# Attention rows: another order of transposes, projections and copies on three engines

### What is the reference?

```python
zn = _layer_norm(z, ln_gamma, ln_beta)
q, k, v, g = (proj(Wq), proj(Wk), proj(Wv), proj(Wg))      # 4 heads of 32, N = 256
scores = jnp.einsum('bijhc,bikhc->bihjk', q, k) / np.sqrt(C)
scores = scores + bias[:, None]
attn = jax.nn.softmax(scores, axis=-1)
o = jnp.einsum('bihjk,bikhc->bijhc', attn, v)
o = jax.nn.sigmoid(g) * o
return o.reshape(B, N, N, N_HEAD * C) @ Wout
```

### Which lines change?

TensorE now transposes the second head right after the first, ahead of the projections of gates and values. ScalarE stores queries and keys after the second head's exponentials instead of ahead of them, and takes the gate after the fourth head's exponentials. VectorE does the residual at the end of its step, after the second head's copy and the copy of the values. The copy of the values no longer waits for the gate; the gate waits for the values, and the next queries and keys wait for the gate.

```diff
@@ TensorE, project_qk
                 if u >= 1:
-                    pe.wait_ge(v_ready, r)
+                    pe.wait_ge(g_ready, r)
@@ TensorE, step
                     sums(i - 1, u - 1)
                 if here:
                     transposes(i, u, 0)
+                    transposes(i, u, 1)
                 if before(i, N - AHEAD):
                     project_gv(i + AHEAD, u + AHEAD)
-                if here:
-                    transposes(i, u, 1)
                 if u >= 1:
                     output(i - 1, u - 1)
@@ VectorE, value
                 dve.wait_ge(gv_done, r + 1)
-                dve.wait_ge(g_ready, r + 1)
@@ VectorE, step
                     bias_max(i, u, 3)
-                if u >= 1:
-                    residual(i - 1, u - 1)
                 if here:
                     copy_pt(i, u, 1)
                 if before(i, N - AHEAD):
                     value(i + AHEAD, u + AHEAD)
+                if u >= 1:
+                    residual(i - 1, u - 1)
@@ ScalarE, gate
-                act.wait_ge(gv_done, r + 1)
+                act.wait_ge(v_ready, r + 1)
@@ ScalarE, step
                     exponentials(i, u, 0)
+                    exponentials(i, u, 1)
                 if before(i, N - AHEAD):
                     keep_qk(i + AHEAD, u + AHEAD)
                 if here:
-                    exponentials(i, u, 1)
                     copy_pt(i, u, 0)
                     exponentials(i, u, 2)
+                    exponentials(i, u, 3)
                 if before(i, N - AHEAD):
                     gate(i + AHEAD, u + AHEAD)
-                if here:
-                    exponentials(i, u, 3)
```

### What did one profiled run look like?

The page is one execution under the profiler, slowest core; times in us unless marked ns, Lnnn a source line. Parts: engine busy times, 40 slices in busy tenths (PEclk is TensorE's granted clock), DMA queues, the critical chain, the costliest instruction groups (busy, mean ns, idle before and its releaser), DMA issues. The chain is left out here.

```text
span 3747.4 us, 98846 instructions
## 1 busy us (share of the span) xinstructions
PE 2958.4 (79%) x28695; PEld 2540.6 (68%) x28695; DVE 2568.4 (69%) x8195; ACT 2211.7 (59%) x5951; POOL 1845.7 (49%) x1899
## 2 busy tenths in 40 slices
PE   0176667999999999999999999307999898935565
PEld 0166666777777777777777777206999898934555
DVE  6899996888888888888888888485555454511222
ACT  0133333888888888888888888303555455522222
POOL 0377774445555555444444445226667565303444
PEclk9999999999999999999999999758999899968899
DMA  7444442333333333333333333328475848366654
GB/s 286 149 148 144 143 138 85 72 78 78 78 78 77 78 78 78 78 78 78 78 78 78 78 78 78 102 55 149 126 186 128 157 132 165 89 228 248 249 190 187
DMA packets 660340, 457.26 MB, mean 122 GB/s; under 512 B 312231, under 2 KB 591034, under 8 KB 652843
## 3 DMA queue, kind: packets, MB, share of 16 engines
q1 hardware_dynamic: 644062, 354.44, 37.2%
q10 hardware_dynamic: 16128, 100.67, 7.0%
HBM read 271.28 MB, written 170.15 MB: 118 GB/s over the span
## 5 line engine op out<-in xcount | busy, mean ns | idle before, releaser
L826 ACT ACTIVATE at_p<-at_p,at_top 128x256 f32<-128x256 f32 x2048 | 1016.3, 500 | 13.6 <-DVE at_top L740 3.1
L1173 PE MATMUL cv_cp<-cv_tk,cv_xc 128*128 128x96 f16 (+1 forms) x4608 | 691.4, 259 | 98.6 <-DMA cv_xl<-cv_xc 70.7
L740 DVE CUSTOM_DVE_ANT_0 at_p<-at_s,nbias 128x256 f32<-128x256 f32 x2048 | 759.7, 418 | 1.6 <-PE at_s L648 1.2
L1173 PE MATMUL cv_cp<-cv_tk,cv_xl 128*128 128x36 f16 (+1 forms) x4608 | 622.5, 220 | 9.7 <-issue 9.7
L1173 PEld LDWEIGHTS cv_cp<-cv_tk,cv_xc 128*128 128x128 f16 x4608 | 549.3, 157 | 105.2 <-issue 104.1
L662 PE MATMUL at_ptp<-ident,at_p 128*128 128x128 f32 x4096 | 587.2, 276 | 2.3 <-ACT at_p L826 2.3
L866 POOL TENSOR_TENSOR at_rb<-at_rec,half 128x256 f32<-128x256 f32 x256 | 158.0, 617 | 861.9 <-DVE at_rec L755 861.9
L1173 PEld LDWEIGHTS cv_cp<-cv_tk,cv_xl 128*128 128x128 f16 x4608 | 564.8, 154 | 9.3 <-issue 6.3
L662 PEld LDWEIGHTS at_ptp<-ident,at_p 128*128 128x128 f32 x4096 | 458.7, 141 | 88.5 <-issue 84.2
L834 ACT ACTIVATE at_pt<-at_ptp 128x512 f32<-128x512 f32 x512 | 305.8, 597 | 187.6 <-PE at_ptp L662 152.4
L1149 POOL TENSOR_TENSOR cv_raw<-cv_raw,mean 128x1024 f32<-128x1024 f32 x80 | 240.6, 3007 | 345.6 <-DMA cv_raw<-x_halo 345.6
(11 more groups left out here) (148 smaller groups left out, 6197.1 us busy)
## 6 DMA issues: line engine op xcount, KB each, us to landing
cv_raw<-x_halo SPq DMA_DIRECT2D x80, 512.0 KB, 7.1
st_x<-in_x_dram SPq DMA_DIRECT2D x8, 4096.0 KB, 12.1
no_x<-in_x_dram SPq DMA_DIRECT2D x512, 64.0 KB
zn_transposed<-no_z ACTq DMA_DIRECT2D x64, 512.0 KB, 3.2
at_znt<-zn_transposed SPq DMA_DIRECT2D x256, 128.0 KB, 2.2
at_x<-in_x_dram SPq DMA_DIRECT2D x512, 64.0 KB
x_rows<-at_x SPq DMA_DIRECT2D x512, 64.0 KB
x_halo<-at_x SPq DMA_DIRECT2D x512, 64.0 KB
```

Of the source, the lines that this page charges most:

```text
L740: last = dve.tensor_tensor_reduce(out=probs[u % 2][:, h, j, :], in0=s_ps[h][:, j, :], in1=b["nbias"][:, j, h, :], scale=1.0, scalar=3.0e38 ...
L826: last = act.activation(row, row, ACT.Exp, scale=-1.0, bias=top[u % 2][:, j, h:h + 1], accum_out=tot[u % 2][:, j, h:h + 1])
L1173: last = nc.tensor.matmul(to, blocks, taps, start=last is None, stop=(high == 1 and arow == 2 and side == 1))
```

### What were the times without the change?

| what | us |
|---|---|
| median of 3 runs (lowest, highest) | 3747.33 (3736.34, 3752.86) |
| profiled execution: own time, span | 3749.25, 3747.4 |
| busy over the span: TensorE, VectorE, ScalarE | 2958.4, 2568.4, 2211.7 |
| busy in the 300 us from 1000: TensorE, VectorE, ScalarE | 294.54, 251.07, 264.93 |
| granted TensorE clock in those 300 us | 1.00 |
| value copies on VectorE in the 1200 us from 800 | 179 (one a row: 6.7 us a row) |
| second weights' matmuls of the queries and keys start (same row as below) | 1407.89 |
| one head's two bias pieces on VectorE, from start to the second maximum's read | 1408.43 to 1409.20 |
| VectorE's wait before the residual of this row | 0.88 |
| projections of gates and values of this row | 1410.38 to 1411.26 (next start) |
| output product, then scores, then the next transposes: starts | 1411.69, 1412.23, 1413.31 |

### Did it help?

Run time stayed within half a per cent, up by 0.28%.

The kernel after takes 3756.68 us (median of 18 runs, 3745.17 to 3759.96), the kernel before 3745.30 us beside it (18 runs). The ratio is 1.0028, with a 95% interval from 1.0019 to 1.0037: slower by 11 us, or 0.3%.

A forecast was written before the change was run, and what follows sets the result against it. The prediction took a new loop over VectorE, ScalarE and TensorE to bound the attention row: 4.20 us to the projections, then 0.88, 0.54 and 1.08, 6.70 us a row, saving 5 us. It forecast 3738 us, range 3695 to 3772.

The forecast's parts named there:

- The wait of VectorE and its 0.2 us: VectorE's 0.8 us wait for the output product, before the residual; once filled, the last head's copy starts about 0.2 us sooner.
- this path alone: Attention row through the last head's transposes, VectorE's copy and the values product: some 6.57 us a row, worth 38 us.
- The new loop: Attention, from transposes through copy, bias pieces, second exponentials and store to projections: 4.20 us, and 6.70 us a row.
- an early store: ScalarE's store of queries and keys coming early enough: the row reaches 6.57 us and the kernel 3709 us.
- the sum of the loop: Attention row: 4.20 us to the projections, then 0.88, 0.54 and 1.08, giving 6.70 us; saving about 0.02 us a row.
- the one from the copy's start to the first bias piece: VectorE, from the last head's copy, starting at 1.12 us, to the first bias piece: 0.55 us.
- The handover to TensorE: From ScalarE's store of queries and keys to TensorE's projections: 0.15 us.
- the stretch from the gate projection to the next transposes: TensorE: projections 0.88 us, output product 0.54 us, scores 1.08 us.
- Hardly any change: Whole kernel: hardly any change expected; chance of staying within 0.5% 0.40, faster by over 0.5% 0.36, slower 0.24.
- The strongest way to the slower side: Attention: the new loop's handovers cost 0.1 us more, so projections wait longer; 6.80 us a row, 3768 us.

### Why was the prediction wrong in its direction, and right in most of its mechanism?

**What the measured 11 us are.** They are the sum of a gain and a larger loss in the attention stage, over 256 rows. Moving the residual to the end of VectorE's step is the gain: with that alone the kernel took 3719.45 us against 3747.24, and the attention 26.2 us less than before. The loss is the new order on TensorE and ScalarE, which puts the second head's exponentials in front of the gate and value projections: they have to be done before the second head's transposes and before the store of queries and keys, and the projections stand behind both. This is the main cause. When the second head's exponentials of the changed kernel covered 64 columns in place of 256, and nothing else was altered, its attention fell from 1732.3 to 1693.4 us (39.0 us), and the kernel to 3718.29 us. A gain of 26.2 and a loss of 37 or so (1732.3 less the 1695.4 us with the residual moved alone) make the 10.7 us of the attention.

**The wait of VectorE and its 0.2 us.** Right for the rows that had it. The prediction said that the last head's copy would start about 0.2 us sooner; it starts 1.13 us after the transposes, in place of 1.35 in two rows of three of the kernel before. The third row had 1.13 us already, which the prediction did not see: the 6.72 us that it took for a row are the mean of rows of 6.78 and 6.61 us. It also said that this path alone would give 6.57 us a row and 3709 us; with the residual moved alone all rows took 6.61 us and the kernel 3719.45. A copy that starts at 1.13 us takes 0.69 us, and not the 0.64 of the row that was read, and the values wait for its end.

**The new loop.** Right in the links that it named: copy, bias pieces, exponentials, store, projections. With the second transposes put back behind the projections the row grew to 7.20 us, because the store holds the projections at the same distance from the transposes (4.17 us, against 4.18 in the changed kernel). But the prediction also said that with an early store the row would reach 6.57 us, and that is wrong. With the store alone put back ahead of the exponentials the row stayed at 6.77 us, because the second head's transposes, which also stand in front of the projections, waited for the exponentials instead. So putting back either of the two moves alone does not mend the row.

**The step that failed: the sum of the loop.** The prediction put it at 6.70 us a row, 0.02 below the 6.72 of before, and so forecast a gain of 5 us, or about 3742 us; its 3738 us stand another 4 us lower. The loop takes 6.77 us in the row read here (6.76 on average), and the comparison with 6.72 turns round. The term that was mis-sized is the one from the copy's start to the first bias piece: 0.61 us in place of 0.55. The rest nearly cancels. The copy's start is 0.01 later, the bias pieces and the handover to ScalarE are 0.01 shorter each, the exponentials 0.02 longer. The handover to TensorE was taken as 0.15 where 0.06 is seen, but the stretch from the gate projection to the next transposes is 2.59 us in place of 2.50 (0.88, 0.54 and 1.08), so that these two together came out as forecast. 0.01 + 0.06 - 0.01 - 0.01 + 0.02 - 0.09 + 0.09 is 0.07 us, or 18 us over 256 rows; the measured 3756.68 us lie 14 us above the sum's 3742 and 19 us above the forecast. The term of 0.55 us was taken from a row in which the copy began late, 1.35 us after the transposes, and took 0.64 us. In the short rows of the same kernel, and in every row of the changed one, the copy begins at 1.13 us and takes 0.69 us. The right term thus stood in the trace of the kernel before, one row earlier. A term should come from rows in the state that the change will make.

**Hardly any change** came true, and not by luck: the gain and the loss were both foreseen, they nearly cancel, and the sign hung on that one term. **The strongest way to the slower side** was named as dearer handovers, 6.80 us a row and 3768 us. The direction was that and the amount about half of it, but the reason was another: the handovers cost no more than was put down for them (0.04 us from VectorE to ScalarE in place of 0.05, and 0.15 to TensorE with the slower gate projection counted in).

**Where the wait hid.** The waits view of the changed kernel shows no wait of TensorE at all in the 1000 us from 1000, and TensorE busy for 299.56 of 300 us; yet the projections were about 0.15 us late in each row. The kernel with the residual moved alone shows 299.58 of 300 us, at 6.61 us a row: the busy share cannot tell the two apart. The Trainium skill, Perfetto Trace Analysis, section "Optimization Strategy", says to look for gaps on the engine that limits and to find the semaphore behind each. Here the measurement differs: there was no gap to find. The same page, section "Tensor Engine Instruction (MATMUL, LD_WEIGHTS)", says that the end of a TensorE instruction is an estimate worked out from its size, and this trace agrees: the transposes are recorded until 1407.76 and the projection from 1407.60, which leaves no room for the wait, while the starts show 0.94 us for the eight transposes where 0.87 is enough.

### What carries over to other kernels?

Before work is moved ahead on one engine, follow what it waits for around the whole loop, over all engines, and add up that loop beside the old one; here the rows of the two kernels differ by 0.04 us (6.72 and 6.76), and one term of 0.06 us decided the sign. Look first whether all rows are alike: a mean of 6.72 us stood for rows of 6.78 and 6.61 us, and the terms of the long ones did not hold for the changed kernel. Each engine works through its list in order, so what is moved ahead hands its own wait to everything behind it: once the second head's transposes, or the store, stood behind the second exponentials, so did the projections, and putting back either one alone gave 7.20 or 6.77 us a row, not 6.61. A change of several moves is worth taking apart: the one move that filled a real wait was worth 28 us, and the others cost more than that, 37 us.

### What did the runs show of the hardware?

- A held TensorE can be seen by its weight loads: 0.11 us ahead of the matmul when it runs through, 0.01 us ahead when it was held. The first group of two matmuls after the hold then took 0.52 us to the next group's start rather than 0.43 or 0.44. The Trainium skill, Perfetto Trace Analysis, section "Tensor Engine Instruction (MATMUL, LD_WEIGHTS)", says that weights can be loaded into a background buffer and that this is not looked into thoroughly; the 0.11 us of lead in this trace agree with it.
- VectorE's copy of the last head's 128x512 from PSUM took 0.64 us in the rows of the kernel before in which it started 1.35 us after the transposes, and 0.69 us in the rows in which it started at 1.13 us, as in all rows of the changed kernel and with the residual moved alone. What makes the late copy shorter was not tried.
- The convolution stage, which no edit touched, lasted from 798.2 to 811.2 us in the six profiles, at a granted clock of 0.92 or 0.93. A kernel whose attention was 2.5 us longer than that of the changed kernel had a span 10.2 us longer (3767.4 against 3757.2), 7.1 us of it in that stage. This stays open.
